# A selective state-space stage on one core: the two directions, the skip term, the gate and the new x are summed by VectorE in the y bank, and GpSimd takes all 32 products with C

### Which function is being tuned?

```python
def _ssm(x, dbc_w, dtp_w, dtp_b, A_log, Dp):
    A = -jnp.exp(A_log)
    dbc = jnp.einsum('bld,ed->ble', x, dbc_w)
    delta, Bm, Cm = jnp.split(dbc, [DT_RANK, DT_RANK + D_STATE], axis=-1)
    delta = jax.nn.softplus(jnp.einsum('blr,dr->bld', delta, dtp_w) + dtp_b)
    dA = jnp.exp(delta[..., None] * A)
    dBu = delta[..., None] * Bm[:, :, None, :] * x[..., None]
    # h = dA * h + dBu ;  y = sum over n of h * C
    return y + x * Dp

def _block(x, p):
    skip = x
    xn = (x - mu) / jnp.sqrt(var + LN_EPS) * ln_g + ln_b
    xp = jnp.einsum('bld,ed->ble', xn, pw) + pb
    z = jax.nn.silu(xp)
    xf = jax.nn.softplus(jnp.einsum('bld,ed->ble', xp, cfw) + cfb)
    x1 = _ssm(xf, ...)
    xb = jax.nn.softplus(jnp.einsum('bld,ed->ble', xr, cbw) + cbb)   # xr: xp reversed in time
    x2 = _ssm(xb, ...)[:, ::-1, :]
    return x1 * z + x2 * z + skip
```

### What was edited?

1. `ASIDE` is empty: GpSimd makes all 32 products of a turn.
2. `scale_y`, `combine`, `gate` and `update` go, with the jobs sk_0, sk_1, comb0 and comb1 of TensorE. In their place VectorE works in the bank `y_ps` itself: `forward_half` (two instructions, after the scans of units 13 and 21) and `backward_half` (five, after those of units 29 and 5 of the next turn). Each instruction waits for the one before by the semaphore `summed`; `y_taken` is raised by the last one.
3. ScalarE makes D u from SBUF, 128 x 1024 for each direction, at k = 10 and 11 (`skip0`, `skip1`), instead of the copies out of `pp`; `w_d` (128 x 128) becomes `d_kept` (128 x 1).

```diff
-    ASIDE = (3, 6, 15, 17, 20, 24)
+    ASIDE = ()
+    SUMS = 10
 
     front = {1: "rest1_0", 3: "rest1_1", 22: "rest0_0", 24: "rest0_1"}
-    back = {0: "BC1_0", 1: "low1_0", 2: "BC1_1", 3: "low1_1", 4: "xc_0", 5: "xc_1", 6: "comb0",
-            7: "var_0", 8: "var_1", 9: "fold", 10: "sk_0", 11: "sk_1", 12: "xp_0", 13: "xp_1",
+    back = {0: "BC1_0", 1: "low1_0", 2: "BC1_1", 3: "low1_1", 4: "xc_0", 5: "xc_1", 7: "var_0", 8: "var_1", 9: "fold", 12: "xp_0", 13: "xp_1",
             14: "cf_0", 15: "cf_1", 16: "cb_0", 17: "cb_1", 19: "dt0_0", 20: "dt0_1",
-            21: "BC0_0", 22: "low0_0", 23: "BC0_1", 24: "low0_1", 25: "dt1_0", 26: "dt1_1", 30: "comb1"}
+            21: "BC0_0", 22: "low0_0", 23: "BC0_1", 24: "low0_1", 25: "dt1_0", 26: "dt1_1"}
...
-    act_a = Ahead("rstd xn w_d cf_exp cf_ln cb_exp cb_ln dt0_exp dt0_ln lr0 dt1_exp dt1_ln rates")
-    act_e = Ahead("lr1 z")
+    act_a = Ahead("rstd xn d_kept cf_exp cf_ln cb_exp cb_ln dt0_exp dt0_ln lr0 dt1_exp dt1_ln rates")
+    act_e = Ahead("lr1 z skip0 skip1")
...
-                def combine(t, half):
-
-                    pe.wait_ge(y_taken, t * GROUPS + (4, 3)[half])
-                    M(pp[:, :], ident, g_fwd[:, halves[half]], start=True, stop=False)
-                    M(pp[:, :], ident, g_bwd[:, :], start=False, stop=False)
-                    M(pp[:, :], ident, skip[:, halves[half]], start=False, stop=True).then_inc(job_made, 1)
...
-                    elif name[:2] == "sk":
-                        pe.wait_ge(act_ahead, act_a.after("w_d", t))
-                        M(pp[:, :], w_d[:, :], u[0][:, in_half(name)], start=True, stop=False)
-                        M(pp[:, :], w_d[:, :], u[1][:, in_half(name)], start=False, stop=True).then_inc(job_made, 1)
-                    elif name == "comb0":
-                        combine(t - 1, 0)
-                    elif name == "comb1":
-                        combine(t, 1)
...
-                        A(w_d[:, :], ident, ACT.Copy, scale=vec(V_D)).then_inc(act_ahead, 1)
+                        A(d_kept[:, :], vec(V_D), ACT.Copy).then_inc(act_ahead, 1)
...
-                            act.wait_ge(job_read, serial(t, "comb0", last))
+                            act.wait_ge(y_taken, t * GROUPS)
                         A(z, xp[:, :], ACT.Silu).then_inc(act_early, 1)
                         nc.scalar.preload_act_table_set("natural_log_exp_and_others")
+                    elif k in (10, 11):
+                        d = k - 10
+                        act.wait_ge(act_ahead, act_a.after("d_kept", t))
+                        act.wait_ge(pool_ahead, pool_a.after(f"u{d}", t))
+                        ge(act, y_taken, t * GROUPS)
+                        A(skip[d][:, :], u[d][:, :], ACT.Copy, scale=d_kept[:, :]).then_inc(act_early, 1)
...
-                def update(t):
-
-                    G.tensor_tensor(x_of(t + PAIRS), x_of(t + PAIRS), gz[:, :], ALU.add).then_inc(updated, 1)
...
-                            pool.wait_ge(job_made, serial(body, "sk_1"))
+                            pool.wait_ge(act_early, act_e.after("skip0", body))
                         softplus(u[0], 0)
                     elif k == 16:
                         pool.wait_ge(act_ahead, act_a.after("cb_ln", t))
+                        if running:
+                            pool.wait_ge(act_early, act_e.after("skip1", body))
...
-                def scale_y(t, group):
-
+                def own_sum(t, n):
+
+                    dve.wait_ge(summed, SUMS * t + n)
+
+                def forward_half(t, group):
+
+                    half = unit(GROUP * group)[1]
                     dve.wait_ge(y_added, t * COUPLES + 4 * (group + 1))
-                    d, half, _, _ = unit(GROUP * group)
                     if group == 0:
                         dve.wait_ge(pool_ahead, pool_a.after("dx0", t))
-                    elif group == 2:
+                    V.tensor_tensor(y_ps[:, :], dx[0][:, halves[half]], y_ps[:, :], ALU.mult).then_inc(summed, 1)
+                    dve.wait_ge(act_early, act_e.after("skip0", t))
+                    own_sum(t, group + 1)
+                    V.tensor_tensor(g_fwd[:, halves[half]], skip0[:, halves[half]], y_ps[:, :], ALU.add).then_inc(y_taken, 1)
+
+                def backward_half(t, group):
+
+                    half = unit(GROUP * group)[1]
+                    done = 4 * group - 6
+                    dve.wait_ge(y_added, t * COUPLES + 4 * (group + 1))
+                    if group == 2:
                         dve.wait_ge(pool_early, pool_e.after("dx1", t))
-                    out = g_fwd[:, halves[half]] if d == 0 else g_bwd[:, :]
-                    V.tensor_tensor(out, dx[d][:, halves[half]], y_ps[:, :], ALU.mult).then_inc(y_taken, 1)
-
-                def gate(half):
-                    V.tensor_tensor(gz[:, halves[half]], z[:, halves[half]], pp[:, :], ALU.mult).then_inc(job_read, 1)
+                    V.tensor_tensor(y_ps[:, :], dx[1][:, halves[half]], y_ps[:, :], ALU.mult).then_inc(summed, 1)
+                    dve.wait_ge(act_early, act_e.after("skip1", t))
+                    own_sum(t, done + 1)
+                    V.tensor_tensor(y_ps[:, :], skip1[:, halves[half]], y_ps[:, :], ALU.add).then_inc(summed, 1)
+                    own_sum(t, done + 2)
+                    V.tensor_tensor(y_ps[:, :], g_fwd[:, halves[half]], y_ps[:, :], ALU.add).then_inc(summed, 1)
+                    own_sum(t, done + 3)
+                    V.tensor_tensor(y_ps[:, :], z[:, halves[half]], y_ps[:, :], ALU.mult).then_inc(summed, 1)
+                    own_sum(t, done + 4)
+                    x = x_of(t + PAIRS)[:, halves[half]]
+                    V.tensor_tensor(x, x, y_ps[:, :], ALU.add).then_inc(y_taken, 1)
 
                 def turn(t, first, last):
 
@@ -719,27 +717,18 @@
                         scan(t, k)
                         if k - 3 in ASIDE:
                             output_aside(t, k - 3)
-                        if k == 4 and not first:
-                            scale_y(t - 1, 3)
-                        elif k == 7 and not first:
-                            dve.wait_ge(job_made, serial(t, "comb0", last))
-                            gate(0)
-                        elif k in (12, 20, 28):
-                            scale_y(t, (k - 12) // GROUP)
-                        elif k == 31:
-                            dve.wait_ge(job_made, serial(t, "comb1", last))
-                            dve.wait_ge(act_early, act_e.after("z", t))
-                            if not first:
-                                dve.wait_ge(updated, t)
-                            gate(1)
+                        if k == 5 and not first:
+                            backward_half(t - 1, 3)
+                        elif k in (13, 21):
+                            forward_half(t, (k - 13) // GROUP)
+                        elif k == 29:
+                            backward_half(t, 2)
...
-                scale_y(TURNS - 1, 3)
-                dve.wait_ge(job_made, serial(TURNS - 1, "comb1", True) + 1)
-                gate(0)
+                backward_half(TURNS - 1, 3)
```

More of the change, by code:

```diff
@@ L90, in serial @@
             return opening.index(name) + 1
-        i = (own_jobs if last else everything).index(name)
-        missing = isinstance(body, int) and body == 0 and i < everything.index("comb0")
-        return body * FULL + len(opening) + i + (1 if missing else 0)
+        return body * FULL + len(opening) + (own_jobs if last else everything).index(name) + 1
     class Ahead(Steps):
@@ L131, in ssm_stage @@
         spare = t_sb[:, :, :].rearrange("p a c -> p (a c)")
-        z, gz, g_fwd, skip = (spare[:, i * L:(i + 1) * L] for i in range(4))
-        g_bwd = sb("g_bwd", [P, HALF])
+        z, g_fwd, skip0, skip1 = (spare[:, i * L:(i + 1) * L] for i in range(4))
+        skip = [skip0, skip1]
         u, delta, dx, q = some("u", [P, L]), some("delta", [P, L]), some("dx", [P, L]), some("q", [P, L])
@@ L379, in job @@
                             ahead(t + 1, name)
-                    elif not (first and name == "comb0"):
+                    else:
                         own(t, name, last)
@@ L537, in between, with early @@
                         A(rates[:, :], par[:, W_ALOG:W_ALOG + QUADS * P], ACT.Exp).then_inc(act_ahead, 1)
-                def early(t, k, first, last):
+                def early(t, k, first):
                     if k == 7:
@@ L569, in turn @@
                         job(t, back.get(k), last)
-                        early(t, k, first, last)
+                        early(t, k, first)
                         if not last:
@@ L617, in early @@
                         G.tensor_tensor(dx[1][:, :], delta[1][:, :], u[1][:, :], ALU.mult).then_inc(pool_early, 1)
-                    elif k == 5 and not first:
-                        pool.wait_ge(job_read, serial(t, "comb0", last))
-                        update(t - 1)
                     elif k == 6:
@@ L657, in ahead, with turn @@
```

(12 more changed lines are left out.)

16 lines of the change are left out of this document (6 added, 10 removed).

### Where does the old version spend its time?

How to read it: one execution, slowest core, us unless ns; L and a number is a source line. 1 busy time by engine, 2 the same in 40 slices (tenths; PEclk the granted TensorE clock), 3 DMA queues, 4 the chain that set the end, 5 groups by cost and what they waited for, 6 DMA issues and landing times. The chain is left out here.

```text
span 10457.2 us, 141133 instructions
## 1 busy us (share of the span) xinstructions
PE 8121.1 (78%) x46087; PEld 3466.5 (33%) x46087; DVE 6897.7 (66%) x7530; ACT 5220.6 (50%) x7189; POOL 6066.0 (58%) x3431
## 2 busy tenths in 40 slices
PE   0158778887888788877887878789978999985769
PEld 0112222222222222222222223323336777763532
DVE  8747777777777777777777773367745555544144
ACT  0046666666666666666666642256734554441123
POOL 0047777777777777777777764320027777764047
PEclk8579999999999999999999988789969999985579
DMA  0032222222222222222222231000022222220022
GB/s 10 0 81 79 78 82 82 78 78 79 83 82 77 77 80 84 76 79 80 84 78 77 79 94 9 3 8 1 1 7 43 28 28 26 27 26 7 0 67 89
DMA packets 258965, 561.47 MB, mean 54 GB/s; under 512 B 102019, under 2 KB 125571, under 8 KB 256435
## 3 DMA queue, kind: packets, MB, share of 16 engines
q1 hardware_dynamic: 211538, 540.50, 18.4%
q0 software_dynamic: 47136, 17.04, 3.7%
HBM read 504.92 MB, written 50.92 MB: 53 GB/s over the span
## 5 line engine op out<-in xcount | busy, mean ns | idle before, releaser
L603 POOL TENSOR_TENSOR hC<-h,Cb 128x1024 f32<-128x1024 f32 x1248 | 3085.1, 2488 | 1287.1 <-PE y_ps L313 1275.8
L692 DVE TENSOR_TENSOR_SCAN h<-dA,B_ps 128x512 f32<-128x512 f32 x1536 | 1763.9, 1203 | 509.3 <-PE B_ps L304 276.4
L692 DVE TENSOR_TENSOR_SCAN h<-dA,h,B_ps 128x512 f32<-128x512 f32 x1536 | 1856.5, 1261 | 267.6 <-PE B_ps L304 154.2
L428 ACT ACTIVATE dA<-ring 128x1024 f32<-128x1024 f32 x1536 | 1482.0, 1019 | 359.9 <-PE ring L289 353.2
L286 PE MATMUL ring<-delta,rates 32*128 32x512 f32 x6144 | 973.1, 705 | 707.7 <-ACT dA L428 617.1
L2774 POOL DMA_INDIRECT g_got<-scratch_node,g_idx x1152 | 1147.2, 996 | 359.9 <-issue 350.8
L2824 PE MATMUL g_pick<-g_third,g_hot 128*128 128x256 bf16 x10752 | 1262.5, 274 | 0.0
L2824 PEld LDWEIGHTS g_pick<-g_third,g_hot 128*128 128x128 bf16 x10752 | 1021.0, 98 | 204.5 <-issue 82.1
L289 PE MATMUL ring<-q,stk 32*128 32x512 f32 x6144 | 933.3, 680 | 0.0
L313 PE MATMUL y_ps<-hC,stk 128*32 128x512 f32 x6144 | 821.4, 607 | 4.4 <-POOL hC L603 4.4
L2870 ACT ACTIVATE g_hot<-g_fill 128x512 bf16<-128x512 f32 x896 | 485.8, 594 | 652.2 <-PE g_fill L2807 651.1
(11 more groups left out here) (514 smaller groups left out, 13066.3 us busy)
## 6 DMA issues: line engine op xcount, KB each, us to landing
Cb<-scratch_c_rows SPq DMA_DIRECT2D x3072, 128.0 KB, 2.7
eb_share<-scratch_gate_rows SPq DMA_DIRECT2D x128, 256.0 KB, 3.5
par<-in_ssm SPq DMA_DIRECT2D x48, 643.5 KB, 3.9
scratch_edge<-g_out SPq DMA_DIRECT2D x64, 384.0 KB, 2.3
g_got<-scratch_node,g_idx POOLq DMA_INDIRECT x1152
scratch_c_rows<-rows SPq DMA_DIRECT2D x192, 64.0 KB, 2.4
scratch_place<-s_zero SPq DMA_DIRECT2D x4, 1024.0 KB, 10.6
g_tgt<-scratch_place SPq DMA_DIRECT2D x1, 4096.0 KB, 15.1
```

What stands on the lines that cost most here:

```text
L428: A(dA[k % DECAYS][:, :], ring[k % 2][:, :], ACT.Exp, scale=-1.0).then_inc(e_read, 1)
L603: G.tensor_tensor(in_two(hC[k % OUTS]), in_two(hst[k % STATES]), spread(k), ALU.mult).then_inc(prod_ready, 1)
L692: V.tensor_tensor_scan(out[:, ::step], dA[k % DECAYS][:, halves[dh]][:, ::step], B_ps[k % 2][:, ::step], begin, ALU.mult, ALU.add).then_in ...
```

### What were the times without the change?

| what | value |
|---|---|
| median of 3 runs | 10425.17 us (10395.93 to 10428.9) |
| the profiled execution, its own time | 10459.02 us |
| its span | 10457.2 us |
| busy share of the span | PE 78%, VectorE 66%, GpSimd 58%, ScalarE 50% |
| first and last scan of the stage start at | 653.2 and 6236.7 us |

### What was predicted before the run?

No engine is full; waits between engines, mostly a TensorE-ScalarE loop, set the pace. 2.2 + 0.9 + 0.15 - 1.0 = 2.25 us a turn, times 48 = 108 us, giving 10317 us; 8 in 10 from 10170 to 10500.

### Did it help?

Run time went down by 1.6%.

The kernel with the change takes 10248.39 us (median of 4 runs, 10239.95 to 10260.53), the kernel before 10410.55 (4 runs, 10391.49 to 10428.9): ratio 0.9835, 95% interval 0.9822 to 0.9848. The 162 us won are 3.4 us a turn, where the forecast had 2.25 (10317 us). The profiled execution of the change took 10244.48 us.

The account below looks back on a forecast made before the run.

Parts of the forecast that it names:

- the three places: Stretches of the TensorE-ScalarE loop the change reaches: units 10 to 13, 28 to 31, 4 to 7; 2.2, 0.9, 0.15 us won.
- Dependent operations: VectorE's sums in y_ps: 0.85 us per operation (0.69 plus 0.16 idle), 4.25 us for a sum of five.
- The fourth rival: More is won: dependent operations overlap by 0.07 us like scans, a sum of five takes 3.1 us; 10190 us, chance 0.14.
- Place 3: Units 4 to 7: E(7), the exponents' issue at unit 7, comes at 3122.0 against 3122.15; 0.15 us a turn won.
- Place 2: Units 28 to 31: exponents of unit 31 come 6.0 us after those of 29; gain 1.6 or 0.25, taken as 0.9.
- Place 1: Units 10 to 13: skips move to ScalarE, xn then waits for GpSimd's xhat; 1.7 or 2.9 us won, taken as 2.2.
- The clock: TensorE idles six us more a turn, so its granted clock falls 0.7 of a hundredth: 1.0 us a turn lost.
- the 1.4 us for each hundredth: Turn time per hundredth of granted clock, from turns of 117.53 us at 0.93 and 123.28 at 0.89.
- GpSimd hidden: GpSimd's 95.7 us a turn against 86.3 costs nothing; products ready 1 to 4 us early, tightest at unit 0's add.
- The contention: GpSimd's products fall to 2.36 us; the rival kept them at 2.49, about 2.2 us lost, 10422 us, chance 0.04.
- the prediction's own signs: Signs of being right: dependent operations 0.8 to 0.9 us, E(11) to E(13) near 6 us, GpSimd's y_ps waits some 13 us.
- one sign of being wrong: Steps of the exponents changing in places other than the three the change was said to reach.

Follow-up runs that it names:

- after with the three fills: The changed kernel with TensorE repeating the input-spreading product before units 12, 18 and 20, results unchanged: 10107.46 us, ratio to before 0.9696.
- The fills: Repeated input-spreading products of TensorE added to the changed kernel: at units 18 and 20 10136.97 us, at units 12, 18 and 20 10107.46 us.
- two of these fills: Repeated input-spreading products at units 18 and 20, here added to the kernel before the change: 10334.43 us, ratio 0.9932.
- the same shortened sum: The changed kernel with sums divided 5 forward and 3 backward: 10394.59 us; with repeated products at units 12, 18 and 20 added, 9979.82 us.
- the kernel with longer sums: Two more cancelling dependent operations in each backward sum, against the changed kernel with repeated products at units 12, 18 and 20: 10400.24 us.

### Why the prediction came out as it did

The direction and the three places were right, the size was short: 10317 us forecast, 10248 measured, 3.4 us a turn instead of 2.25. Of the 69 us between the two, 15 are the kernel before, whose median went from 10425.17 to 10410.55 with a fourth run. In the forecast's own terms the sum was 2.2 + 0.9 + 0.15 - 1.0 = 2.25; between the two traces it is 2.82 + 1.00 + 0.80 - 0.3 = 4.3.

- **Dependent operations: mis-sized.** The step that failed is the 0.85 us each (0.69 and the 0.16 of rows 9). They measure 0.73, and 0.91 only for the last. A sum of five takes 3.7 instead of 4.25 us, 0.55 less. The pair in rows 9 was the nearest row, and its gap is not that of operations which stay in y_ps. The fourth rival's 0.62 was too low: operations that wait for each other do not overlap like scans. The Trainium skill, "VectorE: DVE Perf Modes", The DRAIN you can't avoid, says that a semaphore after each operation costs nothing extra. The trace shows nearly that: 0.03 us of idle between the end of one and the start of the next. The prediction equated this rule with the fourth rival, which is not the same: without idle and without overlap a sum is 5 x 0.69 = 3.45 us, where the rival had 3.1.
- **Place 3: mis-sized for that reason.** 0.15 forecast, 0.80 measured (7.29 to 6.49); 0.55 of the difference is the shorter sum.
- **Place 2: right size by luck, with two errors that cancel.** 0.9 forecast, 1.00 measured. The step after is 5.5, not 6.0, as the sum is shorter; the step before was 6.52 on average and not 6.9, as only 18% of the turns had the half clock of rows 4.
- **Place 1: mechanism right, size short.** 2.2 forecast, 2.82 measured. xhat bounds it as said, to 0.05 us. But I took the middle of the two turns of rows 4 and 5, as if they were equally common. In the trace of before the step took 7.7 us in 5 of 47 turns and 9.4 in the other 42, and the exponents alone don't show it: in this turn of 9.38 us (timeline of TensorE) the first row of E(11) ran at full clock and the second, 1.04 us at full clock, took 1.62.

```profile
1036.71 1.14 PE L286 MATMUL ring<-delta,rates 32*128 32x512 f32 x8 [2.54 <-ACT dA L428]
1037.68 1.62 PE L289 MATMUL ring<-q,stk 32*128 32x512 f32 x8
```

So place 1 is two things. At full clock the step went from 7.73 us to 6.17 (after with the three fills), 1.6 us, near the 1.7 forecast for the turn of rows 4; that this comes from the skip products was shown by putting them back, 7.7 us in the turns at full clock. The other 1.2 are half clock that held up the step in nearly every turn before and hardly does now, though E(11) still runs at it.

- **The clock: size not settled, wrong in kind.** 1.0 us was forecast as an average loss. Outside the three places the steps add 0.3 us between the traces: E(31) to E(1) +0.94, E(7) to E(9) +0.18, and the others together 0.8 less. Against the medians (3.4 won, 4.6 at the places) the loss is 1.2. The mean granted clock hardly moved (0.94 in rows 1, 0.93 after), so the 1.4 us for each hundredth was of no use: what counts is which exponents fall, and whether the step waits for them. The fills add work and still take 2.3 to 2.8 us off a turn of after; so much the clock costs there at least. It isn't all the change's doing, as two of these fills took 1.9 us a turn off before too (by the medians, with a wide scatter).
- **GpSimd hidden: right in sum, wrong as a margin of 1 to 2 us at unit 0.** Six more products cost nothing in the kernel before (ratio 0.9994) and products made twice at units 13, 21 and 29 cost nothing visible after. Between dx_1 and xhat the margin is none: 0.85 us of wait in after, 2.4 us fully paid when 2.4 are added, 0.55 won by moving xhat. The rule of the Trainium skill, "GPSIMD Engine Reference", Engine selection (elementwise work to VectorE, as GpSimd takes about twice as long) holds for one operation (2.33 to 2.41 us against 1.19 at best) and did not decide here.
- **The contention** went as forecast: products take 2331/2352/2414 ns in after.
- Forecast beside the sum: the adds at units 6 and 30 wait for VectorE, 0.64 to 0.80 us, and GpSimd waits for y_ps 12.3 us a turn against the 13 expected. Of the prediction's own signs, the step of place 1 came at 6.4 us (near 6 was said), the operations missed the 0.8 to 0.9, and one sign of being wrong appeared: the step from E(31) to E(1), not one of the three, changed.

Not settled: why single executions of one kernel differ in which exponents fall, and with it the 1.0 us between the traces and the medians.

### What carries over to other kernels?

When work leaves the path, look at what the engine with the gated clock does in the time set free: the same shortened sum cost 146 us with its idle stretches left open (10248.39 to 10394.59) and won 128 us with them filled (10107.46 to 9979.82). A margin on an engine belongs to a stretch, not to its total: GpSimd took 9.4 us more work a turn at no more cost than 4.7, but between two deadlines 2.4 us more cost 2.6. For a chain of dependent small operations take the duration from rows of the same kind and bank; a pair from another stage was off by 0.12 us each, which five operations at two places multiply. And where a step has two lengths, count the turns of each before taking a mean: the middle of one turn of either kind was 8.5 us where the mean was 9.2.

### What did the runs show of the hardware that I had not expected?

- Half clock, met behind an idle stretch of TensorE, also meets jobs that had no idle time of their own: in the kernel with longer sums the add after 3.31 us of idle took 1.94 instead of 1.06 us, and E(31), 2.7 us later and with no idle time ahead of it, 2.09 instead of 1.14, as in every turn.
- Repeated products, 18 a turn, each of some 0.23 us, took 111 us off a kernel of 10248 (ratio to before 0.9726 instead of 0.9835); with 12 more, 141 (0.9696).
- An operation of VectorE in a chain within one PSUM bank starts 0.03 us after the one before has ended. The last one, which adds the bank to x_sb, starts 0.22 us after, but neither SBUF nor x_sb is the reason. In the first turn, written out with a fixed address for x, it starts 0.04 us after (first two rows below). The second forward operation, which writes SBUF too, starts 0.04 us after as well (last two rows). In the 46 turns of the loop the address of x is taken from the loop counter, and a register instruction of some 0.13 us stands on VectorE's queue for line 712 in each of them (92 times, never for the four sums written out); the idle time fits it.

```profile
756.63 0.69 DVE L709 TENSOR_TENSOR y_ps<-t_sb,y_ps 128x512 f32<-128x512 f32 x1
757.36 0.69 DVE L712 TENSOR_TENSOR x_sb<-x_sb,y_ps 128x512 f32<-128x512 f32 x1
...
2948.49 0.67 DVE L690 TENSOR_TENSOR y_ps<-dx,y_ps 128x512 f32<-128x512 f32 x1
2949.20 0.69 DVE L693 TENSOR_TENSOR t_sb<-t_sb,y_ps 128x512 f32<-128x512 f32 x1
```

- GpSimd's products run at 2.35 us beside the sums in y_ps as beside the old scalings and gates, where with VectorE's own products of two SBUF tiles they reached 3.36: 2330/2357/2440 ns in the kernel with only the products moved, and in after (tile h):

```profile
L588 POOL TENSOR_TENSOR hC<-h,Cb x1536: 2331/2352/2414, 654.7 to 6035.2; 128x1024 f32<-128x1024 f32 x192
```
